# Combine weights of a small mixture of experts: spread over 128 partitions by matrix products, or through DRAM

**Profile.** The page is one execution under the profiler, slowest core; times in us unless marked ns, Lnnn a source line. Parts: engine busy times, 40 slices in busy tenths (PEclk is TensorE's granted clock), DMA queues, the critical chain, the costliest instruction groups (busy, mean ns, idle before and its releaser), DMA issues.

```text
span 382.9 us, 7130 instructions
## 1 busy us (share of the span) xinstructions
PE 354.1 (92%) x1843; PEld 288.8 (75%) x1843; DVE 331.5 (87%) x1078; ACT 253.3 (66%) x460; POOL 124.9 (33%) x175
## 2 busy tenths in 40 slices
PE   0577799999999999999999999999999999999895
PEld 0465588888787878878787878878788887878674
DVE  1777978989999898989989898999989899997984
ACT  1233686777768676785868677786867678586663
POOL 5517401606143250705225160613425070431100
PEclk9989999999999999999999999999999999999998
DMA  6422000302103030300203030110303030000001
GB/s 183 128 83 84 0 1 3 110 2 64 47 2 110 0 110 0 107 2 27 82 0 110 0 110 0 47 63 0 110 0 110 0 100 10 24 3 2 27 1 57
DMA packets 28242, 18.35 MB, mean 48 GB/s; under 512 B 1042, under 2 KB 28228, under 8 KB 28228
## 3 DMA queue, kind: packets, MB, share of 16 engines
q1 hardware_dynamic: 27904, 17.98, 15.2%
q10 hardware_dynamic: 324, 0.21, 0.3%
HBM read 13.99 MB, written 4.19 MB: 47 GB/s over the span
## 4 chain that ended last, share of the span: by engine, by line
PE 55%; DVE 26%; issue 8%; ACT 4%; POOL 3%; DMA 2%; DVEq 1%; SPq 0%; POOLq 0%; ACTq 0%
PE bankY L894 13%; PE bankH L894 12%; PE bankB L894 10%; PE bankA L894 10%; PE bankC L894 4%; DVE gc L741 4%; DVE z L670 3%; DVE gc_lo L747 3%; DVE gap L706 3%; PE bankO L967 2%; POOL rs L364 2%; DMA adj_sb<-in_adj 2%; ACT adjT L434 2%; DVE st L656 2%; DVE st L619 2%
## 5 line engine op out<-in xcount | busy, mean ns | idle before, releaser
L483 ACT ACTIVATE g_sb<-bankH,mb1T 128x512 f32<-128x512 f32 x128 | 85.3, 682 | 37.8 <-PE bankH L894 36.3
L747 DVE TENSOR_TENSOR gc_lo<-gc,gc_hi 128x512 fp32r<-128x512 f32 x128 | 89.7, 711 | 7.6 <-ACT gc_hi L491 7.3
L491 ACT ACTIVATE gc_hi<-gc 128x512 fp32r<-128x512 f32 x128 | 80.5, 631 | 18.8 <-DVE gc L741 15.0
L741 DVE TENSOR_TENSOR gc<-g_sb,bankC 128x512 f32<-128x512 f32 x128 | 86.4, 681 | 5.1 <-DVE chosen L718 2.6
L362 POOL TENSOR_TENSOR ve<-mv,ln_eps 128x4 f32<-128x4 f32 x16 | 3.2, 202 | 187.5 <-DVE mv L661 187.5
L894 PE MATMUL bankY<-gc_hi,w_lo 128*128 128x512 f32 x128 | 53.2, 416 | 1.2 <-DVE gc_lo L747 1.2
L894 PE MATMUL bankH<-zT_hi,w_lo 128*128 128x512 f32 x128 | 53.1, 415 | 0.0
L894 PE MATMUL bankY<-gc_lo,w_hi 128*128 128x512 f32 x128 | 50.8, 397 | 0.0
L894 PE MATMUL bankY<-gc_hi,w_hi 128*128 128x512 f32 x128 | 50.7, 396 | 0.0
L894 PE MATMUL bankH<-zT_lo,w_hi 128*128 128x512 f32 x128 | 50.7, 396 | 0.0
L894 PE MATMUL bankH<-zT_hi,w_hi 128*128 128x512 f32 x128 | 50.4, 394 | 0.0
(11 more groups left out here) (137 smaller groups left out, 649.4 us busy)
## 6 DMA issues: line engine op xcount, KB each, us to landing
adj_sb<-in_adj SPq DMA_DIRECT2D x16, 512.0 KB, 4.0
x_sb<-in_x SPq DMA_DIRECT2D x16, 256.0 KB, 3.0
out<-o_sb SPq DMA_DIRECT2D x16, 256.0 KB, 2.3
w_sb<-in_L_ffn_w SPq DMA_DIRECT2D x2, 512.0 KB, 8.2
W_sb<-in_L_gnn_W ACTq DMA_DIRECT2D x1, 128.0 KB, 5.5
W_sb<-in_L_gnn_W SPq DMA_DIRECT2D x1, 128.0 KB, 10.3
b_bc<-in_L_gnn_b ACTq DMA_DIRECT2D x1, 64.0 KB, 6.5
mb_sb<-in_L_ffn_b SPq DMA_DIRECT2D x4, 4.0 KB
```

The lines of the kernel that those rows point to most:

```text
L483: nc.scalar.activation(g_sb[:, e % DEPTH, :], bankH[e % 2][:], ACT.Gelu, bias=mb1T[:, e:e + 1]).then_inc(g_ready, 1)
L491: nc.scalar.activation(gc_hi[:, e % DEPTH, :], gc[:, e % DEPTH, :], ACT.Copy).then_inc(hi_ready, 1)
L741: nc.vector.tensor_tensor(gc[:, e % DEPTH, :], g_sb[:, e % DEPTH, :], bankC[e % 2][:], ALU.mult).then_inc(gc_ready, 1)
L747: nc.vector.tensor_tensor(gc_lo[:, e % DEPTH, :], gc[:, e % DEPTH, :], gc_hi[:, e % DEPTH, :].bitcast(F32), ALU.subtract).then_inc(lo_read ...
```

**Starting point.**

| | before |
|---|---|
| time, median of 3 runs (lowest to highest) | 383.42 us (382.93 to 384.63) |
| profiled execution, its time / its span | 384.65 us / 382.9 us |
| TensorE (PE) busy | 354.1 us, 92% |
| VectorE (DVE) busy | 331.5 us, 87% |
| ScalarE (ACT) busy | 253.3 us, 66% |
| GpSimd (POOL) busy | 124.9 us, 33% |
| mean granted TensorE clock | 0.993 |
| HBM read / written | 13.99 MB / 4.19 MB |
| chain that ended last | PE 55%, DVE 26%, issue 8%, ACT 4% |

**Task.**

```python
def gnn(x, adj):                      # x: layer-normalised, [32, 256, 128]
    h = (1 + eps) * x + einsum('bnm,bmd->bnd', adj, x)
    return relu(h @ W1 + b1) @ W2 + b2          # 128 -> 256 -> 128
def moe(t):                           # t: layer-normalised tokens, 8 experts, top 2
    p = softmax(t @ router_w.T); rw, re = top_k(p, 2); rw = rw / rw.sum(-1)
    combine = zeros([N, 8]); combine[n, re] = rw
    out = t
    for e in range(8):
        out = out + combine[:, e:e+1] * (gelu(t @ w1[e] + b1[e]) @ w2[e] + b2[e])
    return out
x = x + gnn(layernorm(x), adj)
x = x + moe(layernorm(x))
```

**Patch.** The combine weights of a group are written expert-major in one 128x128 tile of four parts (high, low, high again, whole), and one transpose replaces four. ScalarE copies the 32 rows of the whole weights to SBUF; one DMA writes them as one row of 4096 values to DRAM, and four DMAs, one for each pair of experts, read 1024 values each back onto 128 partitions (`c_bc`, 512 KB a DMA). `weigh` reads `c_bc` in SBUF. The eight `spread` products, the selector and `bankC` are gone; the two banks hold the transposed adjacency. The bias product is four products of 128 columns and not one of 512, after the first experts. The small steps `gap`, `tilt` and `c_parts` go from VectorE to GpSimd; the second layernorm is applied by two operations on 512 elements in place of four on 128. `g_sb` has 8 buffers for 4. Every engine's order is new: the experts reach further into the next iteration (`weigh` 3 to 7, all of `low` but the first and all of `down` are now there), with two more iterations at the end, in which absent groups are skipped.

```diff
+            def spread_out(i):                      # SyncE
+                sp.wait_ge(c_whole_ready, i.count(1, 1))
+                for q in range(E // PAIR):
+                    after(sp, cb_in[q], i.count(16, 0))
+                sp.dma_start(c_row[0:1, :], c_whole[WHOLE * PART:(WHOLE + 1) * PART, :]).then_inc(c_flat, 16)
+                sp.wait_ge(c_flat, i.count(16, 16))
+                for q in range(E // PAIR):
+                    after(sp, gc_ready, i.count(E, PAIR * (q + 1) - E))
+                    columns = slice(q * PAIR * TOK, (q + 1) * PAIR * TOK)
+                    sp.dma_start(c_bc[:, q * PAIR:(q + 1) * PAIR, :].rearrange("p e t -> p (e t)"),
+                                 c_row[0, columns].partition_broadcast(P)).then_inc(cb_in[q], 16)
...
                 if not absent(f):
                     load(f, x_view, adj_view)
-                if has(i, -1):
-                    store(i.at(-1), out_view)
+                if not absent(a):
+                    store(a, out_view)
+                if not absent(i):
+                    spread_out(i)
...
             def iteration(i):                       # GpSimd
+                add_bias(i); gap_first(b); combine_weights(b); residual(b)
+                add_self(f); ln2_rstd(i); ln1_rstd(n)
...
+            def c_whole_copy(n):                    # ScalarE
+                act.wait_ge(cT_ps, n.count(1, 1))
+                after(act, c_flat, n.count(16, 0))
+                rows = slice(WHOLE * PART, (WHOLE + 1) * PART)
+                nc.scalar.activation(c_whole[rows, :], bankO[rows, 0:P], ACT.Copy).then_inc(c_whole_ready, 1)
...
             def weigh(i, e):                        # VectorE
                 dve.wait_ge(g_ready, i.count(E, e + 1))
-                dve.wait_ge(cb_ps, i.count(E, e + 1))
+                dve.wait_ge(cb_in[e // PAIR], i.count(16, 16))
                 after(dve, lo_ready, i.count(E, e + 1 - DEPTH))
-                nc.vector.tensor_tensor(gc[:, e % DEPTH, :], g_sb[:, e % DEPTH, :], bankC[e % 2][:],
+                nc.vector.tensor_tensor(gc[:, e % DEPTH, :], g_sb[:, e, :], c_bc[:, e, :],
                                         ALU.mult).then_inc(gc_ready, 1)
...
+            def iteration(i):                       # VectorE; a, b, n, f = i-2, i-1, i+1, i+2
+                top_two(i); weigh(b, 3); choose(i); a_low(n); low(b, 1); output(a); low(b, 2)
+                ln1_stat(f); weigh(b, 4); low(b, 3); weigh(b, 5); first_residual(n); weigh(b, 6)
+                ln2_stat(n); low(b, 4); weigh(b, 7); z_centre(n); low(b, 5); z_scale(n); low(b, 6)
+                weigh(i, 0); low(b, 7); z_low(n); weigh(i, 1); weigh(i, 2); low(i, 0); logits(n)
...
-            def spread(i, e):                       # TensorE
-                pe.wait_ge(cT_ready, i.count(1, 1))
-                after(pe, gc_ready, i.count(E, e))
-                for q in range(2):
-                    mm(bankC[q][:], sel[:, e + q, :], cT[:], True, True).then_inc(cb_ps, 1)
...
+            def iteration(i):                       # TensorE
+                aggregate(n); output_transposes(a); up(b, 6); up(b, 7); down(b, 0); ffn1(n, 1); ffn1(n, 0)
+                up(i, 0); weight_transpose(i); bias(b); ffn2(n); down(b, 1); down(b, 2); up(i, 1); down(b, 3)
+                up(i, 2); up(i, 3); adj_transposes(f, 0); adj_transposes(f, 1); down(b, 4); down(b, 5)
+                z_transposes(n); up(i, 4); up(i, 5); down(b, 6); router(n); down(b, 7)
```

More of the change, by code:

```diff
@@ L69, in gnn_moe_block @@
     DEPTH = 4
-    ROW_TILE = 32
-    CR = 2 * ROW_TILE
+    PAIR = 2
+    PARTS = 4
+    HIGH, LOW, AGAIN, WHOLE = range(PARTS)
+    PART = E * T
+    assert PARTS * PART == P
     x_rows = x.rearrange("g (c p) d -> p (g c) d", p=P)
@@ L91, in gnn_moe_block @@
         eps1 = sb("eps1", [P, 1])
+        one = sb("one", [P, 1])
         half = sb("half", [P, T])
+        plus = sb("plus", [P, T])
         minus = sb("minus", [P, T])
@@ L150, in gnn_moe_block @@
         tilt = sb("tilt", [P, T, E])
[L151 to L155, removed]
+        c_parts = sb("c_parts", [P, PARTS, E, T])
+        cT = sb("cT", [P, P], F32R)
+        c_whole = sb("c_whole", [P, P])
+        c_row = nc.dram_tensor("c_row", (1, E * TOK), F32, kind="Internal").ap()
+        c_bc = sb("c_bc", [P, E, TOK])
+        g_sb = sb("g_sb", [P, E, TOK])
         gc = sb("gc", [P, DEPTH, TOK])
@@ L167, in gnn_moe_block, with starts @@
         bankH = [psum(f"bankH{j}", [P, TOK]) for j in range(2)]
-        bankC = [psum(f"bankC{j}", [P, TOK]) for j in range(2)]
+        bankT = [psum(f"bankT{g}", [P, TOK]) for g in range(GG)]
         bankY = psum("bankY", [P, TOK])
         class LoopBanks:
-            adj, agg, hidden, result = (bankA, bankB), bankA, (bankB, bankA), bankB
+            agg, hidden, result = bankA, (bankB, bankA), bankB
         class StartBanks:
-            adj, agg, hidden, result = bankH, bankC[0], (bankC[1], bankY), bankY
+            agg, hidden, result = bankH[0], (bankH[1], bankY), bankY
+        def starts(n):
+            return n.k is None and n.c == 1
         def banks_of(n):
-            return StartBanks if n.k is None and n.c == 1 else LoopBanks
+            return StartBanks if starts(n) else LoopBanks
         small_weights = sem("small_weights")
@@ L223, in gnn_moe_block @@
         lg_ps = sem("lg_ps")
+        lg_copied = sem("lg_copied")
         lg_ready = sem("lg_ready")
+        top_ready = sem("top_ready")
+        first_ready = sem("first_ready")
+        top_cut = sem("top_cut")
+        rest_ready = sem("rest_ready")
+        chosen_ready = sem("chosen_ready")
         gap_ready = sem("gap_ready")
         th_ready = sem("th_ready")
-        top_step = sem("top_step")
+        route_step = sem("route_step")
         cT_ps = sem("cT_ps")
+        c_whole_ready = sem("c_whole_ready")
         cT_ready = sem("cT_ready")
-        cb_ps = sem("cb_ps")
+        c_flat = sem("c_flat")
+        cb_in = [sem(f"cb_in{q}") for q in range(E // PAIR)]
         h_ps = sem("h_ps")
@@ L240, in gnn_moe_block, with run, opened, absent @@
         o_stored = sem("o_stored")
-        CLEARED, DIAG, CONSTS, SMALL_SETUPS, SETUPS, TOP_STEPS = 6, 8, 13, 7, 11, 9
+        CLEARED, DIAG, CONSTS, SETUPS, ROUTE_STEPS = 8, 10, 11, 7, 6
         block = ctx.enter_context(nc.Block())
[L246 to L261, removed]
+        def run(eng, iteration):
+            for c in range(4):
+                iteration(Step(None, c))
+            with eng.Fori(0, (GROUPS - 6) // 2) as k:
+                iteration(Step(k, 4))
+                iteration(Step(k, 5))
+            for c in range(GROUPS - 2, GROUPS + 2):
+                iteration(Step(None, c))
+        def opened(s, groups):
+            return s.k is None and s.c < groups
+        def absent(s):
+            return s.k is None and not 0 <= s.c < GROUPS
         def after(eng, what, count):
@@ L305, in _ @@
             sp.wait_ge(pool_const, CLEARED)
-            for row in (0, E, ROW_TILE, ROW_TILE + E):
-                sp.dma_start(mb2_sb[row:row + E, :], mb2_rows).then_inc(b2_rows, 16)
+            for part in (HIGH, LOW, AGAIN):
+                for t in range(T):
+                    sp.dma_start(mb2_sb[part * PART + t:(part + 1) * PART:T, t, :], mb2_rows).then_inc(b2_rows, 16)
             def iteration(i):
+                a, f = i.at(-2), i.at(2)
                 if i.k is not None:
@@ L313, in iteration @@
                     sp.lower_val(i.count(GG, GG))
-                    sp.lower_val(i.count(1, 0))
-                if has(i, 2):
-                    x_view, adj_view = rows(i.at(2), x_rows), rows(i.at(2), adj_rows)
-                if has(i, -1):
-                    out_view = rows(i.at(-1), out_rows)
-                if has(i, 2):
+                    sp.lower_val(i.count(1, -1))
+                    sp.lower_val(i.count(16, 0))
+                    sp.lower_val(i.count(16, 16))
+                    for q in range(E // PAIR):
+                        sp.lower_val(i.count(E, PAIR * (q + 1) - E))
+                if not absent(f):
+                    x_view, adj_view = rows(f, x_rows), rows(f, adj_rows)
+                if not absent(a):
+                    out_view = rows(a, out_rows)
+                if not absent(f):
                     sp.wait_ge(xb_ready, i.count(1, 1))
@@ L324, in iteration @@
                     sp.wait_ge(adjT_ps, i.count(GG, GG))
-                    load(i.at(2), x_view, adj_view)
-                if has(i, -1):
-                    store(i.at(-1), out_view)
-            run(sp, iteration, iteration, iteration)
-            last = Step(None, GROUPS - 1)
-            store(last, rows(last, out_rows))
+                    load(f, x_view, adj_view)
+                if not absent(a):
+                    store(a, out_view)
+                if not absent(i):
+                    spread_out(i)
+            run(sp, iteration)
             sp.wait_ge(o_stored, 16 * GROUPS)
```

(266 more changed lines are left out.)

370 lines of the change are left out of this document (99 added, 271 removed).

**Effect.** The changed kernel took 484.26 us (median of 4 runs, 480.36 to 485.67), against 383.89 us before in the same runs: a ratio of 1.26, 95% interval 1.2518 to 1.2683. It is 100 us slower, where 362 us was forecast.

The account below looks back on a forecast made before the run. The prediction took TensorE as the bound of the steady loop, with VectorE close behind. A period of 20.2 us saves about 25 us and the deeper pipeline costs 4: 383.4 - 25 + 4 = 362 us, range 351 to 375.

Parts of the forecast that it names:

- The bound in the loop: In the steady loop TensorE bounds; losing spreading products (1.85 us) brings it to about 19.9 us a group, period 20.2.
- VectorE's share: In the steady loop, cheaper z and small steps moved to GpSimd leave VectorE near 18.5 us a group, just under TensorE.
- The trip through DRAM: Between transpose and first weighing, a write and 512 KB reads (4.0 us to land) take some 7 of about 9 us.
- The strongest way to the other side: On the shared DMA queue, serial broadcasts make VectorE wait some 3 us a group, about 392 us; slower had chance 0.09.
- The sum: Over the whole kernel, 14 to 15 steady groups gain 1.7 us each: 383.4 - 25 + 4 = 362 us.
- Start and end: At the first and last groups, the deeper pipeline leaves the DRAM trip and last experts exposed, charged at 4 us.

**Why the prediction was wrong.**

The main cause of the 100 us is an order, not a cost. In the new program SyncE issues a group's adjacency load behind a broadcast that waits until VectorE has weighed expert 7, and GpSimd adds the diagonal to that adjacency ahead of the reciprocal root for which VectorE waits to scale z. So VectorE stood still before z 14 times, for 8.2 us in the mean and 115.0 us in all. With the diagonal alone moved to the end of GpSimd's iteration, that idle time was 2.4 us and the kernel took 356.97 us, against 384.26 us before; with the load alone moved ahead of the broadcasts it was 2.4 us too, and the one run took 349.98 us. Both are under my 362 us.

- **The bound in the loop, right.** I said that TensorE bounds the loop at a period of 21.9 us, that the eight spreading products cost 1.85 us of it (four pairs of 0.46 us are 1.84), and that it would come to 19.9 us. With the diagonal or the load moved, a period late in the loop is 19.66 or 19.63 us with TensorE busy about 99% of the time; the mean of ten periods is 20.0 or 19.7 us. My period of 20.2 us, with waits between TensorE and VectorE, was 0.2 to 0.5 us too long.
- **VectorE's share, right.** I estimated 18.5 us a group. With the diagonal moved it is busy for 28.06 of 30 us in a window of the loop, which is 18.4 us a period. The two wide operations on z take 685 and 723 ns, 1.41 us, as I said.
- **The trip through DRAM, right in its conclusion.** I said that the row and the broadcasts would be hidden. VectorE hardly waited for either: its idle time before all weighings was 0.3 us in the changed kernel, for ScalarE, and 0.9 and 0.7 us without the stall, with the diagonal or the load moved. A broadcast lands 5.0 us after issue, not the 4.0 that I assumed.
- **The strongest way to the other side, half right.** I saw that loads, stores and broadcasts share one queue, and priced it at 392 us as too little throughput, with VectorE waiting for the weights. The queue did make the kernel slower, but by the order of SyncE's waits: the load was little slower (5.4 us to land, 4.0 before), it was issued late. With an eighth of the broadcast bytes the kernel still took 474.3 us.
- **The sum, wrong by a missing term.** The step that failed is the one from "TensorE then needs about 19.9 us a group" to "I take a period of 20.2 us": it allowed 0.3 us for waits, between TensorE and VectorE alone, and took the new orders of SyncE and GpSimd as free. The old program put the reciprocal root ahead of the diagonal on GpSimd, and on SyncE the only wait on VectorE ahead of a load was that of the store, so that the adjacency was issued 16.5 us before its diagonal. The change put the diagonal first and the load behind a broadcast that waits for the weighing of expert 7, and both orders were in the diff. The missing term is 14 iterations of 8.2 us, or about 115 us, where the gain that I had found was 25.
- **Start and end.** I charged 4 us for the deeper pipeline. The rest beside 16 periods grew from 384.26 - 16 x 21.9 = 34 us to 349.98 - 16 x 19.63 = 36 with the load moved. With the diagonal moved it comes to 356.97 - 16 x 19.66 = 42, but that is not start and end alone: in the profiles of the two runs the row of weights leaves SyncE 1.0 us later for the first group (36.34 against 35.29 us), 8.0 us later for the seventh (158.16 against 150.11) and 8.2 us later for the last. So the early periods, up to 21.4 us long, make this difference. TensorE waits 6.1 us in them for ScalarE's activations, against 0.4 us; why, no run isolates.

The lower clock was a consequence. In the loop of the changed kernel TensorE rested for 7.45 us before z; during the rest the granted clock fell from 1.00 to 0.50, the level of 1.2 GHz, and it stood there until about 234 us in the period read, when TensorE had taken up its products again. With the chain broken in either way the mean clock was back at 0.989 and 0.994. The Trainium skill, "TensorE: Matmul & The Clock Gate", Part 1, says that the throttled clock is the default and that activity releases it; the trace agrees, with 0.50 after the rest and 1.00 before it. Of the 9.0 us by which the stalled period (28.68 us) is longer than one with the chain broken, 8.2 are the stall; the remaining 0.8 us, an estimate by difference, hold what the lower clock cost; no run shows it alone.

GpSimd did not go round its wait: it stood idle for 13.18 us ahead of the diagonal, while the statistics for the next instruction lay ready for 8 us of them. The Trainium skill, "PSUM — Partial Sum Buffer", Engine vs sequencer instructions, states that the queues of ScalarE, VectorE and GpSimd are strict first-in, first-out; the trace agrees.

**What to carry to other kernels.**

When a change rewrites the orders of several engines, follow each new wait round the ring before adding up busy times: for every instruction that waits on a transfer, ask what was issued ahead of that transfer and what it waits for, and what stands behind the waiting instruction in its own engine's program. A prefetch belongs ahead of transfers that wait for buffers in the current iteration, and work for a later group belongs behind work on which the current one depends. Either of two changes of order here turned a kernel 26% slower than before into one 7% faster (diagonal moved) or 9% faster (load moved, one run).

**What the runs showed of the hardware.**

- A broadcast of one row from DRAM to 128 partitions is read from HBM once for every partition: 64 broadcasts of 512 KB are 33.6 MB, and HBM reads rose by 47.57 - 13.99 = 33.6 MB. With the diagonal moved, TensorE was busy for 29.84 of 30 us in a stretch with a DMA share of 0.60, so no cost of this traffic shows there. It did delay other loads: an adjacency landed 5.4 us after issue in the changed kernel, and 4.3 us with an eighth of the broadcast bytes.
- GpSimd and VectorE may slow each other. In the changed kernel two GpSimd operations of 128x32 elements took 535 and 718 ns (means), and three others of the same shape 240 to 270; VectorE's weighing took 683 ns in the median and 1282 at most, and two that overlapped GpSimd's bias addition took 1.88 us together. The Trainium skill, "GPSIMD Engine Reference", 1. Specifications, names an SBUF interface shared with VectorE, with contention for VectorE operations of two SBUF inputs. The weighing has two since the change, which fits, but no run here isolates it.
